# Decoder layer on eight cores: the shifted rows of x as one load, and a new order of the first loads and of VectorE's first steps

## The edit

The host lays out a second array, xn, whose row s is row s+1 of x (the last row repeated, so that the last difference is zero). Its load is one transfer of 128 partitions for each sequence in place of three. In the queue x of sequence 0 goes ahead of the identity, the biases go ahead of x of sequence 1, and the window constants go behind the first weight piece. On VectorE the bias splits stand behind guide_low, and the differences of sequence 1 behind diff_low(0).

```diff
-    x_rows = x.rearrange("b s d -> (b s) d")
...
-        PV_NORM, PV_GT, PV_BV, PV_SUM, PV_MEAN, PV_SCALE, PV_TAPS = 3, 5, 7, 8, 9, 10, 11
+        PV_NORM, PV_BV, PV_GT, PV_SUM, PV_MEAN, PV_SCALE, PV_TAPS = 3, 6, 7, 8, 9, 10, 11
...
             def load_x(b):
                 sp.dma_start(xin[:, b], x[b].rearrange("(t p) d -> p t d", p=P)).then_inc(xin_in[b], 16)
-                lo = b * S + 1
-                sp.dma_start(xs[b][:, 0], x_rows[lo:lo + P, :]).then_inc(xs_in[b], 16)
-                sp.dma_start(xs[b][0:P - 1, 1], x_rows[lo + P:lo + S - 1, :]).then_inc(xs_in[b], 16)
-                sp.dma_start(xs[b][P - 1:P, 1], x_rows[lo + S - 2:lo + S - 1, :]).then_inc(xs_in[b], 16)
+                sp.dma_start(xs[b], xn[b].rearrange("(t p) d -> p t d", p=P)).then_inc(xs_in[b], 16)
...
             load_guides()
+            load_x(0)
             load_ident()
-            load_x(0)
-            load_window()
+            load_biases()
             load_x(1)
             load_ctx(0)
             stage(0)
-            load_biases()
+            load_window()
             stage(1)
...
             def differences(a):
                 dve.wait_ge(xin_in[a], 16)
-                dve.wait_ge(xs_in[a], 48)
+                dve.wait_ge(xs_in[a], 16)
                 tt(dtm[a], xs[a], xin[:, a], ALU.subtract).then_inc(a_dtm[a], 1)
...
             guide_norms()
             differences(0)
             guide_low()
-            differences(1)
+            bias_parts()
             guide_parts()
             diff_low(0)
+            differences(1)
             magnitudes(0)
             blends(0)
             diff_low(1)
-            bias_parts()
             traj_shift(0)
...
-        "x": v["x"], "ctxT": ...
+        "x": v["x"], "xn": np.concatenate([v["x"][:, 1:], v["x"][:, -1:]], axis=1), "ctxT": ...
```

More of the change, by code:

```diff
@@ L46, in band_constants, with decoder_layer @@
     return band, row
-def decoder_layer(nc, x, ctxT, G, WqT, bq, WkT, bk, WvT, bv, WpT, bp, w1T, cw, cb, w2T,
+def decoder_layer(nc, x, xn, ctxT, G, WqT, bq, WkT, bk, WvT, bv, WpT, bp, w1T, cw, cb, w2T,
                   c_ident, c_identb, c_mask, c_band, c_row, c_sel, out):
@@ L1895 @@
     arrays = {
-        "x": v["x"], "ctxT": t(v["ctx_1024"].transpose(0, 2, 1)), "G": v["L0_attn_guidance_trajectories"],
+        "x": v["x"], "xn": np.concatenate([v["x"][:, 1:], v["x"][:, -1:]], axis=1), "ctxT": t(v["ctx_1024"].transpose(0, 2, 1)), "G": v["L0_attn_guidance_trajectories"],
         "WqT": t(v["L0_xattn_Wq"].T), "bq": columns(v["L0_xattn_bq"]), "WkT": t(v["L0_xattn_Wk"].T),
@@ L1905 @@
     per = v["x"].shape[0] // CORES
-    ins = [{f"in_{k}": t(a[c * per:(c + 1) * per]) if k in ("x", "ctxT") else a for k, a in arrays.items()}
+    ins = [{f"in_{k}": t(a[c * per:(c + 1) * per]) if k in ("x", "xn", "ctxT") else a for k, a in arrays.items()}
            for c in range(CORES)]
```

## The program it belongs to

```python
def _L0_attn_ref(embeddings, guidance_trajectories):        # trajectory stage
    diffs = embeddings[:, 1:, :] - embeddings[:, :-1, :]
    windows = diffs[:, jnp.clip(idx, 0, S - 2), :]           # 8 differences before each position
    mag = jnp.linalg.norm(windows, axis=-1, keepdims=True)
    normed = jnp.where(is_valid_mag, windows / jnp.where(is_valid_mag, mag, 1.0), 0.0)
    combined = pos_weights[None, :, :, None] * jnp.tanh(mag * 2.0)
    dots = jnp.einsum('bswd,gd->bswg', normed, guidance_trajectories)
    g_weights = jax.nn.softmax(sims * 2.0, axis=-1)
    influence = jnp.einsum('bswg,gd->bswd', g_weights, guidance_trajectories)
    blended = (1.0 - GUIDANCE_WEIGHT) * normed + GUIDANCE_WEIGHT * influence
    return (blended * combined).sum(axis=2) / weight_sum
...
x = _layernorm(x + _L0_attn_ref(x, guidance_trajectories))
x = _layernorm(x + _L0_xattn_ref(x, ctx, ctx, Wq, bq, Wk, bk, Wv, bv, Wp, bp))   # causal, 16 heads of 32
x = _layernorm(x + _L0_ffn_ref(x, w1, conv_w, conv_b, w2))   # 8-bit activations, ternary weights, conv, silu
```

## The kernel as it stood

| | |
|---|---|
| time, median of 3 runs | 285.48 us (285.12 to 286.5) |
| profiled execution, span of each core | 269.3 to 279.6 us (slowest: core 3); its time as a whole is not given apart |
| busy on the slowest core, TensorE / VectorE / ScalarE / GpSimd | 64% / 60% / 53% / 22% |
| chain of waits, largest shares | queue issuing the shuffles 15.9%, landing of x's shifted rows 6.5% |
| mean granted TensorE clock, core 3 | 0.889 |

### One profiled run, no edit

The page is one execution under the profiler, slowest core; times in us unless marked ns, Lnnn a source line. Parts: engine busy times, 40 slices in busy tenths (PEclk is TensorE's granted clock), DMA queues, the critical chain, the costliest instruction groups (busy, mean ns, idle before and its releaser), DMA issues.

```text
span 279.0 us, 3649 instructions; the slowest of 8 cores (269.3 to 279.6 us)
## 1 busy us (share of the span) xinstructions
PE 183.4 (66%) x1340; PEld 118.0 (42%) x1340; DVE 168.0 (60%) x283; ACT 148.6 (53%) x211; POOL 62.5 (22%) x70
## 2 busy tenths in 40 slices
PE   0202093999995269993298978629996559807980
PEld 0201062338753146761155535326764448703430
DVE  0121299895540036874168724796799689988773
ACT  5004190979790474665035208885768543718482
POOL 7001078255610000053003003530020000060422
PEclk9999998699999577999579979966998797975997
DMA  5434975749967974857675489214300000000003
GB/s 150 116 100 118 287 231 136 201 95 254 326 73 115 254 90 66 249 62 93 89 144 139 92 200 313 109 41 86 138 2 0 0 0 2 0 1 0 0 34 116
DMA packets 75673, 31.57 MB, mean 113 GB/s; under 512 B 60358, under 2 KB 66566, under 8 KB 75016
## 3 DMA queue, kind: packets, MB, share of 16 engines
q1 hardware_dynamic: 75656, 31.34, 46.4%
HBM read 22.95 MB, written 2.10 MB: 90 GB/s over the span
## 4 chain that ended last, share of the span: by engine, by line
SPq 29%; DVE 21%; DMA 14%; PE 14%; ACT 10%; issue 7%; POOL 3%; ACTq 0%; POOLq 0%; DVEq 0%
SPq L383 16%; DMA work<-in_x 7%; SPq L408 6%; DVE parts L1246 5%; DMA rawb<-in_w2T 5%; PE ps_y L1699 3%; DVE work L1237 3%; DMA rawb<-in_w1T 3%; SPq L353 2%; DVE parts L1263 2%; SPq L368 2%; ACT parts L643 2%; PE ps_x L1718 2%; PE ps_o L1648 2%; DVE bvs L1300 2%
## 5 line engine op out<-in xcount | busy, mean ns | idle before, releaser
L1183 DVE TENSOR_REDUCE nmax<-ps_x 128x2 f32<-128x512 f32 (+1 forms) x24 | 16.0, 687 | 15.5 <-PE ps_x L1576 12.2
L1699 PE MATMUL ps_f<-ctxb,w 128*128 128x256 f16 x128 | 19.2, 320 | 5.6 <-DVE work L1237 3.2
L543 POOL TENSOR_TENSOR parts<-qkn,parts 128x256 f16<-128x256 f32 x8 | 10.8, 1411 | 46.9 <-ACT parts L643 46.8
L497 POOL TENSOR_TENSOR sm<-sm,halves 128x1 f32<-128x1 f32 (+1 forms) x14 | 8.8, 625 | 55.5 <-DVE sm L1075 39.8
L654 ACT ACTIVATE q8a<-rawb 128x2048 int8<-128x2048 f32 x8 | 15.3, 1909 | 11.1 <-DMA rawb<-in_w1T 10.9
L676 ACT ACTIVATE q8a<-rawb,wsc 128x2048 int8<-128x2048 f32 x8 | 16.0, 2002 | 8.3 <-DMA rawb<-in_w1T 5.9
L1699 PEld LDWEIGHTS ps_f<-ctxb,w 128*128 128x128 fp8e4 x128 | 14.3, 114 | 10.3 <-DVE work L1237 3.8
L551 POOL TENSOR_TENSOR work<-work,rows 128x1024 f32<-128x1024 f32 x3 | 8.1, 2702 | 46.7 <-ACT rows L643 46.7
L1246 DVE TENSOR_REDUCE parts<-work 128x256 f32<-128x3072 f32 (+1 forms) x4 | 14.7, 3673 | 4.9 <-ACT work L839 4.9
L590 POOL TENSOR_TENSOR wv<-rawb,wv 128x2048 f16<-128x2048 f32 x2 | 8.2, 4082 | 41.4 <-ACT wv L643 41.4
L784 ACT ACTIVATE qkn<-ps_y 128x512 f32<-128x512 f32 x12 | 7.1, 594 | 18.3 <-PE ps_y L1617 16.9
(11 more groups left out here) (247 smaller groups left out, 491.9 us busy)
## 6 DMA issues: line engine op xcount, KB each, us to landing
rawb<-in_w2T SPq DMA_DIRECT2D x8, 1024.0 KB, 8.0
rawb<-in_w1T SPq DMA_DIRECT2D x5, 1024.0 KB, 9.4
work<-qkn SPq DMA_DIRECT2D x48, 64.0 KB, 2.4
wp<-wv SPq DMA_DIRECT2D x12, 128.0 KB, 2.4
ox<-parts SPq DMA_DIRECT2D x24, 64.0 KB, 2.1
xin<-in_x SPq DMA_DIRECT2D x2, 512.0 KB, 8.4
ctxb<-in_ctxT SPq DMA_DIRECT2D x2, 512.0 KB, 11.2
rawb<-in_WvT SPq DMA_DIRECT2D x1, 1024.0 KB, 12.9
```

The source lines that it names most:

```text
L1183: dve.tensor_reduce(dst, ps_x[:, (3 * u + s) % 2].rearrange("p (g k) -> p g k", g=heads), AX.X, ALU.max).then_inc(d_mx, 1)
L1699: last = mm(banks[j % len(banks)][:, i * S:(i + 1) * S], w1[:, kt, ht * P:(ht + 1) * P], xqT[c][:, part, kt], start=(kt, part) == (0, 0), ...
```

## Measured

The edit saved 7.2% of the run time.

The changed kernel takes 265.14 us (median of 4 runs, 263.16 to 266.66) against 285.66 us beside it (285.12 to 286.5): a ratio of 0.9282, 95% interval 0.9217 to 0.9348, 20.5 us less. The spans of the profiled execution (263.81 us as a whole) are 254.2 to 262.0 us, where before's were 269.3 to 279.6; the slowest core's fell by 17.6 us. A ratio is taken from executions in the chip's faster state alone (for the kernel with the one load alone, further down, two of four), a median from all of them, so the two can differ by half a per cent.

What follows compares the result with a forecast made beforehand. The prediction took the kernel to be bound at its start by the queue of loads. Of 27 us saved, 17 would reach the keys' shuffle and the end: 285.5 - 17 = 268.5, predicted as 269 us, range 262 to 277.

Steps and rivals of the forecast that it cites:

- Issuing the 127-row piece blocks the queue for 6.87 us: Load queue at the start, sequence 0: issuing 127 rows of shifted x was said to hold the queue 6.87 us.
- The first difference at about 10 us in place of 19.54: VectorE's start: with the first 1.5 MB in by about 10 us, its first difference comes some 9 us earlier.
- the low part of sequence 0's differences 20 us earlier: VectorE, diff_low(0): now ahead of differences(1), it was to come some 20 us earlier.
- The bias splits, two VectorE operations on one partition: VectorE: 7.7 us, taken for contention with GpSimd, falls to about 1 us, since GpSimd is idle at 12 us.
- 27 us off the way to the trajectory weights: Way to the trajectory weights: 27 us saved by the earlier differences and shorter bias splits together.
- Not all arrives: Before shuffle_k(0): a floor limits the 27 us, so its start moves from 71.80 to near 55 us, 17 us.
- the three floors: Before shuffle_k(0): the weights' loads, three GpSimd splits of 4.1 us each and six 1 MB pieces limit the gain.
- the six 1 MB pieces ahead of the shuffle: Load queue: six 1 MB pieces queued ahead of shuffle_k(0), named as part of the floor, with no size of their own.
- From the shuffle on the shift is carried nearly whole: From shuffle_k(0) to the end: shuffle blocks issue one after another until about 140 us, so the 17 us lasts.
- The strongest way to the other side: Rival: GpSimd splits meet VectorE's trajectory work, earlier shuffles take longer; 286 us; within half a per cent 0.04, slower 0.02.
- The sum, 285.5 - 17 = 268.5: Whole kernel: time before, 285.5 us, less the 17 us shift of shuffle_k(0), gives 268.5 us.

## Afterwards

### Why the prediction was right, and where its sum was off

The main cause of the 20.5 us (285.66 to 265.14, ratio 0.9282) is the 127-row transfer. Before, the next issue behind it held the queue of loads for 6.87 us, and for 8.93 us with sequence 1, and a stretch of 6 us passed in which the DMA engines moved 25 GB/s with a busy share of 0.07 (25 to 31 GB/s and 0.07 to 0.09 on the eight cores). With nothing changed but the load, one even transfer of 128 partitions in place of three, the kernel took 265.76 us where the kernel before, run beside it, took 281.43 (ratio 0.9421). With the two new orders and the old load it took 278.62 (0.9921). With the 127 rows split as 112 and 15, from the same addresses and with no array from the host, it took 264.51 (0.9412). So it was the row count of the transfer, not its source and not its place in the queue. Against 281.43 us the two ways to mend the load gave 15.7 and 16.9 us and the new orders 2.8; the whole change, measured again beside a kernel before of 281.64 us, gave 18.9. How much of the load's share is the late landing of the 127 rows and how much the queue held behind them stays open, as the two come together in every run.

The Trainium skill, "DMA: Bandwidth & Descriptors", section "Why a DMA increments its semaphore by 16 and not by 1", states that a transfer uses the largest number of engines up to 16 that divides the slowest dimension of both its sides, so that 127 partitions leave one engine. The traces agree: 25 GB/s at a share of 0.07, about one sixteenth, for 127 rows, against 283 to 345 GB/s over the same stretch, by core, with 112 and 15.

Point by point:

- "Issuing the 127-row piece blocks the queue for 6.87 us": the cause is right, the instruction is not. The line that lasts 6.87 us is the issue of the 1-row piece behind it; the issue of the 127 rows itself takes 0.43 us. The 1-row piece was not the fault: kept as it was, behind pieces of 112 and 15 rows, its issue takes 0.29 us.
- The first difference at about 10 us in place of 19.54, and the low part of sequence 0's differences 20 us earlier: right. The trace has 9.84 us, and 14.97 in place of 35.36.
- The bias splits, two VectorE operations on one partition, fall from 7.7 us to about 1 us: right in size (12.23 to 13.52 us), and so was the reason, GpSimd operations beside them. But the 6.4 us of waiting that left them was not won. The two GpSimd weight splits that had held them still come, and now hold the next two steps of VectorE for 6.6 us: a two-element operation behind the maximum and the pair that makes the low parts of the weighted differences. These four steps together took 8.9 us before and 9.0 us in the changed kernel (medians of eight cores). With the bias splits put back in their old place the changed kernel took 263.26 us (0.9344), not resolved from 0.9284 for the changed kernel; on seven of eight cores one or both of them took 4.2 to 4.3 us again, and the four steps took 9.4 us.
- 27 us off the way to the trajectory weights, the steps that the first dot products feed: somewhat too much. The maximum of VectorE that opens them went from 48.22 to 23.35 us, which is 24.9.
- "Not all arrives", with the keys' shuffle (the first of the small transfers) near 55 us, a shift of 17: right, 53.68 us and 18.1. Between 23.35 us and the shuffle 6.8 us of the 24.9 are lost again. Those two steps of VectorE account for 6.6: the two-element operation takes 3.08 us and not 0.16, and the pair 5.11 and not 1.42, both beside GpSimd's 4.1 us weight splits. With those splits cut to 8 of each 512 columns the same steps took 0.16 and 1.42 us, the way from the maximum to the shuffle fell from 30.0 to 23.4 us, and the shuffle started at 48.5 us, against 53.1 us (medians of eight cores). Of the three floors that the prediction named (the weights' loads, the GpSimd splits, the six 1 MB pieces ahead of the shuffle), the splits are the first. The six pieces did not stop a start at 48.5 us; they were not taken away by themselves.
- From the shuffle on the shift is carried nearly whole: right. From its start to the first store of the output the slowest core took 199.3 us before and 199.9 after.
- The strongest way to the other side came true in its first half: the earlier GpSimd splits do meet VectorE's trajectory work, which is the 6.6 us above. Its second half did not: the transfers from the shuffle on took no longer for starting earlier (199.9 us against 199.3).
- The sum, 285.5 - 17 = 268.5, came out 3.4 us too high, while the shift itself was forecast as 17 and came as 18.1 us. The term that was off is the 285.5, a median from which a shift read in another execution is subtracted. The changed kernel's profiled execution took 263.81 us at a span of 262.0, 1.8 us between them; with the same 1.8 us, before's span of 279.6 would be 281.4 (an estimate), 4 us under its median of 285.5, and near what the kernel before took in the later runs (medians 281.43 and 281.64, single ones 278.59 to 288.71). Both kernels measured again, one beside the other, gave 281.64 - 262.70 = 18.9 us, nearer to the forecast shift than the 20.5. What makes the same kernel take 281 in some runs and 285 in others is open; its eight cores differ by 10 us in one execution, and they differ much in the stretch of the small shuffles, where in the kernel before core 2 was done with the keys and queries at 130.6 us and core 3 at 138.1.

### What to carry to other kernels

A stretch in which the DMA share is near 0.07 while the queue's next issue lasts several microseconds can point at a transfer with an awkward row count: split it (127 as 112 and 15) or pad it to 128, before anything is reordered. When a start-up wait of two dozen microseconds is taken away, look at what the engines that shared the wait will now do side by side: here VectorE's small SBUF operations met GpSimd's long ones and gave back a quarter of it. Moving one operation out of the way of a GpSimd split wins nothing if the next one then stands there: add up all the steps beside it, on all cores, before counting a gain. Subtract a shift from a median only after comparing the profiled execution's span with that median.

### What the runs showed of the hardware

- VectorE and GpSimd held each other up on SBUF, in both directions, and in every size that these steps have, from two elements a partition to 512. VectorE's two-element operation ended at 27.15 us, with the GpSimd split of 23.07 to 27.14, and took 3.08 us for 0.16. An operation on one partition took 4.29 us for 0.68 and ended 0.5 us behind the split beside it. A GpSimd split begun 0.1 us behind a VectorE operation of 0.68 us took 4.52 us for 4.07. VectorE's maximum over PSUM kept its 0.69 us beside a split. The Trainium skill, "SBUF — State Buffer", section "SBUF: two separate sides", states that the two engines share one port pair as an exclusive lock held for the whole instruction, and that VectorE needs it in a two-port mode, or for two SBUF inputs beside a GpSimd operation that reads SBUF; these rows agree.
- An issue on the queue can carry the wait for what lies before it: the issue of the 1-row piece behind 127 rows lasted 6.87 us, and behind 112 and 15 rows it lasted 0.29 (both for sequence 0). The issue of the 127 rows itself lasted 0.43 us.
